# A convolution by transform on eight cores: who forms the bases of the pair units' input transform

## The chip, the cores and the metric

One Trainium2 chip, eight NeuronCores. Each core has TensorE (matrix products), VectorE, ScalarE, GpSimd (POOL) and SyncE (SP), which run their own instruction streams in order and meet at semaphores; DMAs move data beside them. Each core computes one image of a batch of eight with the same program. The metric is the device time of the slowest core in microseconds, as the median over runs.

## The reference

A group normalisation (32 groups of 8 channels, over 80 x 80 positions), then a 3 x 3 convolution from 256 to 256 channels whose weights are W0 plus a low-rank part, then the residual:

```
x = x + conv3x3(groupnorm(x), W0) + 2.0 * einsum("or,brhw->bohw", lora_B, conv3x3(groupnorm(x), lora_A))
# x: (8, 256, 80, 80) float32, stride 1, padding 1
```

## The kernel before

The 256 channels are two blocks of 128 partitions (c = 0, 1). The 80 rows are two halves of 40, each of ten tiles of four output rows. Along the rows the convolution is done by a transform with six evaluation points: for each tile, six rows of x are combined into one transformed row per point, matrix products with transformed filters give one product row per point, and these are combined into four output rows.

The points are taken in pairs, each pair in each half a **unit**: `UNITS` lists six, in the order ends of half 0, ends of half 1, pair A of half 0, pair A of half 1, pair B of half 0, pair B of half 1 (units 0 to 5). For a unit s and a block c the steps are:

- `start_transform` (L738, VectorE): the base `common` = scalar times the near rows plus the far rows, both from `xs`, the centred input. For the pair units (2 to 5) one instruction of 1,600 elements per partition makes the bases of both points.
- `end_transform` (VectorE): `t_rows` from `common`. For ends one instruction (L754), for a pair two, plus and minus (L761, L764). It raises `t_ready`.
- `round_hi` (L450, ScalarE): the float16 high part of the scaled `t_rows` into `u`; `round_lo` (L774, VectorE): the float16 remainder.
- `product` (L986, TensorE): for each of the four products (two points, two blocks of output channels) the sums over input blocks, three taps and hi/lo parts. A product fills two of the eight PSUM banks, so a unit fills all eight.
- `evacuate` (L472, L470, ScalarE): a product from PSUM to `prod`, which raises `prod_ready`. A product of the next unit waits for the evacuation of the same product before it writes that bank. In unit 1 TensorE goes through all four products for input block 0, then all four for block 1.
- `add_pair`, `add_half_pair` (VectorE): the products are added into the output rows in `xs`; SP stores them.

The filters are prepared meanwhile: `filter_step` (L576, VectorE) forms a pair's point filters, `round_w` (L436, ScalarE) and `lo_w` (L710, VectorE) split them into float16 parts.

There are one buffer `common` and one `t_rows` per block, and two buffers `u`. The order of each engine's work is written out by hand in its block of the program. On ScalarE, behind the normalisation: `round_hi(1, 0)`, then for each unit the four evacuations, for unit 0 `round_hi(1, 1)` and four `round_w`, and `round_hi(s + 2, c)`. On VectorE, transforms run ahead of the products: those of unit 2 come ahead of the loop over units, those of units 3 and 4 in its first two rounds, those of unit 5 behind the additions of unit 2. POOL has only constants and halo copies at the start.

Of the kernel before, what the change touches and what calls it, by code (L numbers as in the profile page):

```python
# [16 lines left out]
ALU = mybir.AluOpType  # L17
ACT = mybir.ActivationFunctionType
# [9 lines left out]
NC = CH // P  # L28
# [29 lines left out]
A2, B2 = PA * PA, PB * PB  # L58
POINT_NORM = [A2 * B2] + [2 * A2 * (A2 - B2)] * 2 + [2 * B2 * (B2 - A2)] * 2 + [1.0]
ENDS, PAIR_A, PAIR_B = (0, 5), (1, 2), (3, 4)  # L60
UNITS = [(0, ENDS), (1, ENDS), (0, PAIR_A), (1, PAIR_A), (0, PAIR_B), (1, PAIR_B)]
UNIT_SLOTS = ((4, 5), (2, 3), (0, 1), (0, 1), (4, 5))
LAST = len(UNITS) - 1
# [35 lines left out]
PRODUCTS = [(k, co) for k in range(2) for co in range(NC)]  # L99
LAST_PRODUCTS = [(k, co) for co in range(NC) for k in range(2)]  # L100
FIRST_BY_HALF = 4

# [8 lines left out]
def build(nc, x, w0t, lora_t, out):  # L113
# [3 lines left out]
    with ExitStack() as ctx:  # L117
        def sb(name, shape, dt):
            return ctx.enter_context(nc.sbuf_tensor(name, shape, dt))

        def sem(name):
            return ctx.enter_context(nc.semaphore(name))
# [8 lines left out]
        common = sb("common", [P, NC, HALF_TILES, 2, W], F32)  # L131
# [88 lines left out]
        t_ready = sem("t_ready")  # L220
# [4 lines left out]
        prod_ready = sem("prod_ready")  # L225
        mix_ready = sem("mix_ready")
        y_done = sem("y_done")

        def quarter(c, q):

            r0 = 1 + q % 2 * QUARTER_ROWS
            return xs[:, q // 2, c, r0:r0 + QUARTER_ROWS, :].rearrange("p h w -> p (h w)")
# [5 lines left out]
        def products_of(s):  # L238

            return LAST_PRODUCTS if s >= FIRST_BY_HALF else PRODUCTS  # L240

        def two_rows(half, c, r0, tiles, k=None):

            start = 0 if r0 < 2 else 2
            rows = xs[:, half, c, start:start + HALF_ROWS, :].rearrange("p (t r) w -> p t r w", r=TILE_ROWS)
            if k is not None:
                return rows[:, tiles, r0 - start + k, :]
            return rows[:, tiles, r0 - start:r0 - start + 2, :].rearrange("p t r w -> p t (r w)")

        def both_points(rows, k=None):  # L250

            return rows.rearrange("p t k w -> p t (k w)") if k is None else rows[:, :, k, :]
# [11 lines left out]
        def tiles_of(g):  # L264

            return slice(0, HALF_TILES) if g is None else slice(g * G_TILES, (g + 1) * G_TILES)

        def done(s, c, g=None):

            return NG * (NC * s + c) + (NG if g is None else g + 1)  # L270
# [80 lines left out]
        def _(pool):  # L351
# [34 lines left out]
            copy_halo(0)  # L386
            copy_halo(1)

        @block.scalar
        def _(act):  # L390
            def take_stats(c, n, between=lambda: None):
# [37 lines left out]
            def round_w(n):  # L429
                if n < FOLDED:  # L430

                    act.wait_ge(merged, MERGES * (n // 2 + 1))
                else:

                    act.wait_ge(g_ready, (n - FOLDED) // NC + 1)
                nc.scalar.activation(w_part(w_hi, n), g_tile(n), ACT.Identity, scale=w_scale[:]).then_inc(whi_ready, 1)  # L436
# [7 lines left out]
            def round_hi(s, c, g=None):  # L444
                if s >= 2:

                    act.wait_ge(pe_done, PRODS * (s - 1))

                act.wait_ge(t_ready, done(s, c, g))
                nc.scalar.activation(flat(u[:, s % 2, c, 0, tiles_of(g)]), flat(t_rows[:, c, tiles_of(g)]),  # L450
                                     ACT.Identity, scale=row_scale[:, c:c + 1]
                                     ).then_inc(hi_ready, NG if g is None else 1)
# [10 lines left out]
            def evacuate(s, k, co):  # L463

                j = UNITS[s][1][k]
                act.wait_ge(pe_done, PRODS * s + products_of(s).index((k, co)) + 1)
                src = ps[:, bank_of(k, co):bank_of(k, co) + 2, 0:G_COLS]
                dst = prod[:, co, UNIT_SLOTS[s][k], :].rearrange("p (g n) -> p g n", g=NG)
                if j not in SHARE_OF:
                    nc.scalar.activation(dst, src, ACT.Identity, scale=evac_scale[:, j:j + 1]).then_inc(prod_ready, 1)  # L470
                else:
                    nc.scalar.activation(dst, src, ACT.Identity, scale=evac_scale[:, j:j + 1],  # L472
                                         bias=bias[:, SHARE_OF[j], co:co + 1]).then_inc(prod_ready, 1)


            act.wait_ge(consts_ready, CONSTS)
            nc.scalar.activation(root_first[:], eps_tiny[:], ACT.Sqrt)
            act.wait_ge(tables_ready, len(MEAN_SHARES) + NJ + 2 * TILE_ROWS)
# [34 lines left out]
            for c in range(NC):  # L513
                mean_shares(c)
            round_hi(1, 0)

            act.wait_ge(evac_ready, 1)
            act.wait_ge(bias_ready, NC)
            for s in range(LAST):
                if s == 3:  # L520

                    act.wait_ge(y_done, Y_A0)
                if s == 4:

                    act.wait_ge(y_done, Y_ENDS_0)
                for k, co in products_of(s):
                    evacuate(s, k, co)
                if s == 0:
                    round_hi(1, 1)
                    for n in range(FOLDED, FOLDED + 2 * NC):  # L530
                        round_w(n)
                if s + 2 < len(UNITS):
                    for c in range(NC):
                        round_hi(s + 2, c)
                if s == 1:
                    for n in range(FOLDED + 2 * NC, len(W_ORDER)):
                        round_w(n)

        @block.vector
        def _(dve):  # L540
# [177 lines left out]
            def start_transform(s, c, g=None, k=None):  # L718


                (half, pair), tiles, count = UNITS[s], tiles_of(g), NG if g is None else 1
                if s == 0 and c == 0:
                    dve.wait_ge(pads_zero, 2)


                if s == 0 and g == 0:
                    dve.wait_ge(dve_centred, c + 1)
                    if c == 1:
                        dve.wait_ge(act_centred, 3)
                elif s == 0:  # L730
                    dve.wait_ge(act_centred, (1, 4)[c])
                elif half == 1:
                    dve.wait_ge(act_centred, (5, 7)[c])
                if s >= 1:

                    dve.wait_ge(t_ready, done(s - 1, c))
                near, far, scalar = {PAIR_A: (1, 3, -B2), PAIR_B: (1, 3, -A2), ENDS: (2, 4, -(A2 + B2))}[pair]
                nc.vector.scalar_tensor_tensor(out=both_points(common[:, c, tiles], k),  # L738
                                               in0=two_rows(half, c, near, tiles, k), scalar=scalar,
                                               in1=two_rows(half, c, far, tiles, k), op0=ALU.mult, op1=ALU.add  # L740
                                               ).then_inc(*((base_first, 1) if k == 0 else (base_ready, count)))

            def end_transform(s, c, g=None, k=None):

                (half, pair), tiles, count = UNITS[s], tiles_of(g), NG if g is None else 1
                if k == 0:
                    dve.wait_ge(base_first, c + 1)
                else:
                    dve.wait_ge(base_ready, done(s, c, g))
                if s >= 1:  # L750

                    dve.wait_ge(lo_ready, done(s - 1, c))
                if pair == ENDS:
                    nc.vector.scalar_tensor_tensor(out=both_points(t_rows[:, c, tiles], k),  # L754
                                                   in0=two_rows(half, c, 0, tiles, k), scalar=A2 * B2,
                                                   in1=both_points(common[:, c, tiles], k),
                                                   op0=ALU.mult, op1=ALU.add
                                                   ).then_inc(*((t_first, 1) if k == 0 else (t_ready, count)))
                else:
                    p = PA if pair == PAIR_A else PB  # L760
                    nc.vector.scalar_tensor_tensor(out=t_rows[:, c, :, 0, :], in0=common[:, c, :, 0, :], scalar=p,  # L761
                                                   in1=common[:, c, :, 1, :], op0=ALU.mult, op1=ALU.add
                                                   ).then_inc(t_ready, 1)
                    nc.vector.scalar_tensor_tensor(out=t_rows[:, c, :, 1, :], in0=common[:, c, :, 0, :], scalar=-p,  # L764
                                                   in1=common[:, c, :, 1, :], op0=ALU.mult, op1=ALU.add
                                                   ).then_inc(t_ready, 1)

            def transform(s, c, g=None):
                start_transform(s, c, g)
                end_transform(s, c, g)  # L770

            def round_lo(s, c, g=None):
# [313 lines left out]
```

## Time and profile before

| | us |
|---|---|
| median of 3 runs (range) | 189.44 (189.14 to 189.45) |
| the profiled execution, its own time | 188.69 |
| its span, first to last instruction, slowest core (core 3) | 186.9 |
| spans of the eight cores | 185.3 to 186.9 |
| TensorE busy (share of the span) | 169.5 (91%) |
| VectorE busy | 166.5 (89%) |
| ScalarE busy | 83.0 (44%) |
| POOL busy | 3.5 (2%) |

The profile is of core 3. Loads, statistics and filter preparation fill the first 30 us; unit 0's products begin at 32.42 us, and from 46.84 us TensorE runs without a break to its last product. PE is TensorE's matmul stream, PEld its weight loads, DVE VectorE, ACT ScalarE. In tables of instructions the first column is the start, the second the time from the first start to the last end of the merged instructions, and a bracket gives the engine's idle time before them and what ended it. The granted clock (PEclk) is a share of TensorE's 2.4 GHz.

### The profile page before, as it was taken

The page shows a single profiled execution, that of the slowest core. Times are in us where ns is not written, and L with a number is a line of the kernel's source. Part 1 is how long each engine was busy: PE and PEld are TensorE (multiplying, and loading weights), DVE is VectorE, ACT ScalarE, POOL GpSimd, SP SyncE. Part 2 cuts the span into 40 slices and gives each one's busy share as a digit, 9 for nine tenths or more (in the row PEclk, how much of TensorE's full clock was granted, in tenths as well). Part 3 has the DMA queues.
Part 4 walks back from the last instruction along what each step waited for, and adds up shares of the span by engine and source line. Part 5 has one row for each costly group of instructions (what it writes and reads, how often), then busy time and mean ns, then how long its engine had stood idle before and what let it go on. Part 6 is the DMA issues. An engine that isn't in the chain of part 4 may idle for free.

```text
span 186.9 us, 2353 instructions; the slowest of 8 cores (185.3 to 186.9 us)
## 1 busy us (share of the span) xinstructions
PE 169.5 (91%) x936; PEld 96.4 (52%) x936; DVE 166.5 (89%) x204; ACT 83.0 (44%) x90; POOL 3.5 (2%) x43
## 2 busy tenths in 40 slices
PE   7855917999999999999999999999999999999980
PEld 4312314455555555555555555555555555555570
DVE  3063998899999999999999999999999999999982
ACT  3838887797769564634374080014550111000000
POOL 5000001000000000000000000000000000000000
PEclk9955555699999999999999999999999999999999
DMA  3999998000000000000000000000000000664727
GB/s 74 274 293 330 325 350 290 10 0 0 2 0 0 4 0 0 0 4 0 0 0 4 0 0 2 0 4 0 0 0 0 4 0 0 260 263 182 307 107 288
DMA packets 2938, 15.76 MB, mean 84 GB/s; under 512 B 344, under 2 KB 352, under 8 KB 2528
## 3 DMA queue, kind: packets, MB, share of 16 engines
q1 hardware_dynamic: 2928, 15.62, 24.0%
q8 instruction: 7, 0.11, 0.2%
q14 instruction: 3, 0.02, 0.0%
HBM read 9.07 MB, written 6.55 MB: 84 GB/s over the span
## 4 chain that ended last, share of the span: by engine, by line
PE 72%; DVE 15%; DMA 5%; issue 2%; ACT 2%; SPq 1%; POOL 0%; DVEq 0%; POOLq 0%
PE ps L986 70%; DMA w_full<-w0t_dram 5%; DVE stats L585 4%; DVE xs L935 2%; DVE common L738 1%; DVE t_rows L754 1%; ACT w_lo L414 1%; DVE w_full L556 1%; PE ps L960 1%; DVE w_lo L710 1%; DVE xs L682 1%; ACT u L460 1%; DVE u L774 1%; SPq L307 0%; PE ps L970 0%
## 5 line engine op out<-in xcount | busy, mean ns | idle before, releaser
L986 PE MATMUL ps<-u,w_hi 128*128 128x395 f16 (+3 forms) x588 | 104.7, 333 | 1.5 <-ACT u L460 1.5
L986 PEld LDWEIGHTS ps<-u,w_hi 128*128 128x128 f16 x588 | 57.5, 99 | 44.2 <-issue 3.4
L986 PE MATMUL ps<-u,w_lo 128*128 128x395 f16 (+3 forms) x294 | 53.9, 329 | 0.0
L986 PEld LDWEIGHTS ps<-u,w_lo 128*128 128x128 f16 x294 | 28.6, 98 | 20.2
L472 ACT ACTIVATE prod<-ps,bias,evac_scale 128x800 f32<-128x800 f32 x16 | 15.5, 1013 | 28.1 <-PE ps L986 15.1
L450 ACT ACTIVATE u<-t_rows,row_scale 128x1600 f16<-128x1600 f32 (+1 forms) x12 | 18.2, 1516 | 13.2 <-DVE t_rows L764 9.6
L774 DVE SCALAR_TENSOR_TENSOR u<-t_rows,row_scale,u 128x1600 f16<-128x1600 f32 (+1 forms) x14 | 22.7, 1642 | 1.2 <-ACT u L460 0.7
L738 DVE SCALAR_TENSOR_TENSOR common<-xs 128x1600 f32<-128x1600 f32 (+2 forms) x16 | 22.5, 1403 | 0.0
L556 DVE SCALAR_TENSOR_TENSOR w_full<-ps,w_full 128x512 f32<-128x512 f32 (+1 forms) x10 | 6.0, 632 | 9.9 <-ACT w_lo L414 8.9
L960 PE MATMUL ps<-common 16*128 16x512 f32 (+1 forms) x20 | 12.9, 811 | 0.7 <-DMA common<-lora_dram 0.7
L804 DVE SCALAR_TENSOR_TENSOR xs<-prod,xs 128x800 f32<-128x800 f32 x12 | 11.2, 984 | 0.0
L470 ACT ACTIVATE prod<-ps,evac_scale 128x800 f32<-128x800 f32 x4 | 3.7, 928 | 16.3 <-PE ps L986 16.3
L836 DVE TENSOR_TENSOR xs<-prod,xs 128x1600 f32<-128x1600 f32 x6 | 10.8, 1822 | 0.1
L427 ACT ACTIVATE xs<-xs,neg_mean 128x1600 f32<-128x1600 f32 (+2 forms) x7 | 10.7, 1539 | 0.1
L935 DVE SCALAR_TENSOR_TENSOR xs<-ps,evac_scale,xs 128x400 f32<-128x400 f32 (+2 forms) x20 | 9.3, 542 | 0.6 <-PE ps L986 0.6
L960 PEld LDWEIGHTS ps<-common 16*128 16x128 f32 (+1 forms) x20 | 5.1, 262 | 6.8 <-issue 5.4
L761 DVE SCALAR_TENSOR_TENSOR t_rows<-common 128x800 f32<-128x800 f32 x8 | 7.9, 993 | 0.3
L585 DVE BATCH_NORM_STATS2 stats<-xs 128x6 f32<-128x400 f32 x16 | 8.1, 562 | 0.0
L436 ACT ACTIVATE w_hi<-w_full,w_scale 128x768 f16<-128x768 f32 x8 | 7.2, 924 | 1.8 <-DVE w_full L576 1.7
L754 DVE SCALAR_TENSOR_TENSOR t_rows<-xs,common 128x400 f32<-128x400 f32 (+2 forms) x8 | 7.9, 987 | 0.1
L925 DVE SCALAR_TENSOR_TENSOR xs<-ps,evac_scale,xs 128x800 f32<-128x800 f32 x8 | 7.8, 1045 | 0.1
L764 DVE SCALAR_TENSOR_TENSOR t_rows<-common 128x800 f32<-128x800 f32 x8 | 7.9, 985 | 0.0
(93 smaller groups left out, 99.7 us busy)
## 6 DMA issues: line engine op xcount, KB each, us to landing
xs<-x_dram SPq DMA_DIRECT2D x6, 800.0 KB, 17.8
out_dram<-xs SPq DMA_DIRECT2D x3, 1600.0 KB, 5.7
xs<-x_dram SPq DMA_DIRECT2D x4, 400.0 KB, 19.7
w_full<-w0t_dram SPq DMA_DIRECT2D x2, 768.0 KB, 7.8
out_dram<-xs SPq DMA_DIRECT2D x1, 800.0 KB, 3.6
w_full<-w0t_dram SPq DMA_DIRECT2D x2, 384.0 KB, 8.8
out_dram<-xs SPq DMA_DIRECT2D x1, 480.0 KB, 3.6
out_dram<-xs SPq DMA_DIRECT2D x1, 320.0 KB, 3.1
```

Of the source, the lines that this page charges most:

```text
L427: nc.scalar.activation(rows, rows, ACT.Identity, bias=neg_mean[:, c:c + 1]).then_inc(act_centred, 1)
L450: nc.scalar.activation(flat(u[:, s % 2, c, 0, tiles_of(g)]), flat(t_rows[:, c, tiles_of(g)]), ACT.Identity, scale=row_scale[:, c:c + 1]).t ...
L472: nc.scalar.activation(dst, src, ACT.Identity, scale=evac_scale[:, j:j + 1], bias=bias[:, SHARE_OF[j], co:co + 1]).then_inc(prod_ready, 1)
L585: nc.vector.bn_stats(stats[:, c, at:at + 2, :].rearrange("p n k -> p (n k)"), quarter(c, q)[:, piece * PIECE:(piece + 1) * PIECE]).then_in ...
L738: nc.vector.scalar_tensor_tensor(out=both_points(common[:, c, tiles], k), in0=two_rows(half, c, near, tiles, k), scalar=scalar, in1=two_ro ...
L754: nc.vector.scalar_tensor_tensor(out=both_points(t_rows[:, c, tiles], k), in0=two_rows(half, c, 0, tiles, k), scalar=A2 * B2, in1=both_poi ...
L774: nc.vector.scalar_tensor_tensor(out=flat(u[:, s % 2, c, 1, tiles_of(g)]), in0=flat(t_rows[:, c, tiles_of(g)]), scalar=row_scale[:, c:c + ...
L804: nc.vector.scalar_tensor_tensor(out=y, in0=plane(part[:, co, :]), scalar=scalar, in1=y, op0=ALU.mult, op1=ALU.add).then_inc(y_done, 1)
L836: nc.vector.tensor_tensor(y, part.rearrange("p c (t w) -> p c t w", w=W), y, ALU.add).then_inc(y_done, 1)
L935: nc.vector.scalar_tensor_tensor(out=y, in0=src, scalar=evac_scale[:, at + row:at + row + 1], in1=y, op0=ALU.mult, op1=ALU.add).then_inc(y ...
L960: nc.tensor.matmul(ps[:, n % 8, 0:cols], lora[0:rows, at:at + P], lora_bb[0:rows, 0:cols], start=True, stop=True).then_inc(delta_ready, 1)
L986: return nc.tensor.matmul(plane(ps[:, bank_of(k, co) + bank, 0:(t1 - t0) * W])[:, :, o0:o1], w[:, ci, UNITS[s][1][k], kw, co * P:(co + 1) ...
```

## The change

For the pair units VectorE no longer makes `common`. ScalarE writes the scaled near rows into it (`scale_near`, one activation per unit and block), and POOL then issues a DMA that adds the far rows to it in place (`accum_op=ALU.add`); `end_transform` waits for that DMA. `common` can be written once the transform of the unit before has read it, so `scale_near(s, c)` waits for `t_ready` of unit s - 1, block c. Units 0 and 1 are as before.

```
+DMA_BASES = 2
+BASE_ROWS = {PAIR_A: (1, 3, -B2), PAIR_B: (1, 3, -A2), ENDS: (2, 4, -(A2 + B2))}
...
@@ @block.gpsimd, behind the halo copies
+            for s in range(DMA_BASES, len(UNITS)):
+                half, pair = UNITS[s]
+                for c in range(NC):
+                    pool.wait_ge(near_scaled, NC * (s - DMA_BASES) + c + 1)
+                    nc.gpsimd.dma_start(both_points(common[:, c]), two_rows(half, c, BASE_ROWS[pair][1], tiles_of(None)),
+                                        accum_op=ALU.add).then_inc(far_added[c], 16)
...
@@ @block.scalar
+            def scale_near(s, c):
+                half, pair = UNITS[s]
+                near, _, scalar = BASE_ROWS[pair]
+                act.wait_ge(t_ready, done(s - 1, c))
+                nc.scalar.activation(both_points(common[:, c]), two_rows(half, c, near, tiles_of(None)),
+                                     ACT.Identity, scale=scalar).then_inc(near_scaled, 1)
...
             round_hi(1, 0)
+            for c in range(NC):
+                scale_near(2, c)
...
-                for k, co in products_of(s):
+                for n, (k, co) in enumerate(products_of(s)):
                     evacuate(s, k, co)
+                    if n < NC and 1 <= s < LAST - 2:
+                        scale_near(s + 3, n)
                 if s == 0:
                     round_hi(1, 1)
                     for n in range(FOLDED, FOLDED + 2 * NC):
                         round_w(n)
+                if s == 0:
+                    for c in range(NC):
+                        scale_near(3, c)
                 if s + 2 < len(UNITS):
...
@@ @block.vector, end_transform
+                elif s >= DMA_BASES:
+                    dve.wait_ge(far_added[c], 16 * (s - DMA_BASES + 1))
                 else:
                     dve.wait_ge(base_ready, done(s, c, g))
...
             def transform(s, c, g=None):
-                start_transform(s, c, g)
+                if s < DMA_BASES:
+                    start_transform(s, c, g)
                 end_transform(s, c, g)
```

The order of ScalarE's work around the evacuations of units 0 and 1, before (L450 is `round_hi`, L472 `evacuate`, L436 `round_w`):

```order
L450 ACTIVATE u<-t_rows,row_scale 128x1600 [waits t_ready]
L472 ACTIVATE prod<-ps,bias,evac_scale 128x800 [waits pe_done,bias_ready,evac_ready]
L472 ACTIVATE prod<-ps,bias,evac_scale 128x800 [waits pe_done] x3
L450 ACTIVATE u<-t_rows,row_scale 128x1600 [waits t_ready]
L436 ACTIVATE w_hi<-prod,w_scale 128x768 [waits g_ready] x4
L450 ACTIVATE u<-t_rows,row_scale 128x1600 [waits t_ready,pe_done] x2
L472 ACTIVATE prod<-ps,bias,evac_scale 128x800 [waits pe_done] x4
```

and the same place now (`round_hi` is L465, `evacuate` L487, `round_w` L451, `scale_near` L496):

```order
L465 ACTIVATE u<-t_rows,row_scale 128x1600 [waits t_ready]
L496 ACTIVATE common<-xs 128x1600 [waits t_ready] x2
L487 ACTIVATE prod<-ps,bias,evac_scale 128x800 [waits pe_done,bias_ready,evac_ready]
L487 ACTIVATE prod<-ps,bias,evac_scale 128x800 [waits pe_done] x3
L465 ACTIVATE u<-t_rows,row_scale 128x1600 [waits t_ready]
L451 ACTIVATE w_hi<-prod,w_scale 128x768 [waits g_ready] x4
L496 ACTIVATE common<-xs 128x1600 [waits t_ready] x2
L465 ACTIVATE u<-t_rows,row_scale 128x1600 [waits t_ready,pe_done] x2
L487 ACTIVATE prod<-ps,bias,evac_scale 128x800 [waits pe_done]
L496 ACTIVATE common<-xs 128x1600 [waits t_ready]
L487 ACTIVATE prod<-ps,bias,evac_scale 128x800 [waits pe_done]
```

Two scalings, each with a wait on `t_ready`, now stand ahead of the evacuations of unit 0, two ahead of `round_hi` of unit 2, and one behind each of the first two evacuations of unit 1.

The order of VectorE's work from the last transform of unit 1 to the transforms of unit 2, before (L576 is `filter_step`, L774 `round_lo`):

```order
L754 SCALAR_TENSOR_TENSOR t_rows<-xs,common 128x1600 [waits lo_ready,base_ready]
L576 SCALAR_TENSOR_TENSOR prod<-w_full 128x2x768 [waits merged]
L774 SCALAR_TENSOR_TENSOR u<-t_rows,row_scale,u 128x1600 [waits hi_ready]
L576 SCALAR_TENSOR_TENSOR prod<-w_full,prod 128x2x768 [waits g_step]
L576 SCALAR_TENSOR_TENSOR prod<-w_full,prod 128x2x768 [waits g_ready]
L738 SCALAR_TENSOR_TENSOR common<-xs 128x1600 [waits t_ready]
L761 SCALAR_TENSOR_TENSOR t_rows<-common 128x10x80 [waits lo_ready,base_ready]
L764 SCALAR_TENSOR_TENSOR t_rows<-common 128x10x80
L738 SCALAR_TENSOR_TENSOR common<-xs 128x1600 [waits t_ready]
```

and now:

```order
L786 SCALAR_TENSOR_TENSOR t_rows<-xs,common 128x1600 [waits lo_ready,base_ready]
L606 SCALAR_TENSOR_TENSOR prod<-w_full 128x2x768 [waits merged]
L807 SCALAR_TENSOR_TENSOR u<-t_rows,row_scale,u 128x1600 [waits hi_ready]
L606 SCALAR_TENSOR_TENSOR prod<-w_full,prod 128x2x768 [waits g_step]
L606 SCALAR_TENSOR_TENSOR prod<-w_full,prod 128x2x768 [waits g_ready]
L793 SCALAR_TENSOR_TENSOR t_rows<-common 128x10x80 [waits lo_ready,far_added0]
L796 SCALAR_TENSOR_TENSOR t_rows<-common 128x10x80
L793 SCALAR_TENSOR_TENSOR t_rows<-common 128x10x80 [waits lo_ready,far_added1]
```

The two instructions on `common` are gone, and the transforms wait for `far_added`, the DMA's semaphore.

## Rows read from the trace of the kernel before

**Rows 1.** The page, part 1: busy us (share of the span) xinstructions.
```profile
PE 169.5 (91%) x936; PEld 96.4 (52%) x936; DVE 166.5 (89%) x204; ACT 83.0 (44%) x90; POOL 3.5 (2%) x43
```

**Rows 2.** The chain of waits in order of time: start us, us, what.
```profile
49.15 129.30 PE ps L986 x762
```

**Rows 3.** Windows: stretch, us, busy PE, PEld, DVE, ACT, POOL, granted clock, DMA, GB/s.
```profile
59.32:83.72 24.40, 24.40 (x145) 14.10 (x144) 24.13 (x19) 13.75 (x13) 0.00 (x0) 1.00 0.01 1
83.72:108.12 24.40, 24.40 (x145) 14.10 (x144) 24.23 (x19) 10.63 (x10) 0.00 (x0) 1.00 0.00 1
```

**Rows 4.** Timeline of TensorE: start us, us, engine, line, operation, operands, count.
```profile
59.32 2.20 PE L986 MATMUL ps<-u,w_hi 128*128 128x400 f16 x12
...
102.02 4.23 PE L986 MATMUL ps<-u,w_hi 128*128 128x400 f16 x24
106.09 2.20 PE L986 MATMUL ps<-u,w_lo 128*128 128x400 f16 x12
```

**Rows 5.** VectorE's groups from 59 to 178 us: count | busy us, mean ns | idle.
```profile
L738 DVE SCALAR_TENSOR_TENSOR common<-xs 128x1600 f32<-128x1600 f32 x8 | 14.6, 1819 | 0.0
...
L761 DVE SCALAR_TENSOR_TENSOR t_rows<-common 128x800 f32<-128x800 f32 x8 | 7.9, 993 | 0.3
```

**Rows 6.** ScalarE's groups over the span.
```profile
L450 ACT ACTIVATE u<-t_rows,row_scale 128x1600 f16<-128x1600 f32 x10 | 16.3, 1627 | 11.6 <-DVE t_rows L764 9.6 <-DVE t_rows L754 1.9
L472 ACT ACTIVATE prod<-ps,bias,evac_scale 128x800 f32<-128x800 f32 x16 | 15.5, 1013 | 28.1 <-PE ps L986 15.1 <-DVE xs L804 12.9
...
L427 ACT ACTIVATE xs<-xs,neg_mean 128x1600 f32<-128x1600 f32 x4 | 6.4, 1612 | 0.0
```

**Rows 7.** Timeline of ScalarE around the evacuations of unit 0.
```profile
56.38 1.63 ACT L450 ACTIVATE u<-t_rows,row_scale 128x1600 f16<-128x1600 f32 x1 [1.91 <-DVE t_rows L754]
58.08 3.75 ACT L472 ACTIVATE prod<-ps,bias,evac_scale 128x800 f32<-128x800 f32 x4
```

**Rows 8.** Timeline of VectorE in the same stretch.
```profile
54.46 1.82 DVE L754 SCALAR_TENSOR_TENSOR t_rows<-xs,common 128x1600 f32<-128x1600 f32 x1
...
59.92 1.82 DVE L754 SCALAR_TENSOR_TENSOR t_rows<-xs,common 128x1600 f32<-128x1600 f32 x1
...
63.58 1.89 DVE L774 SCALAR_TENSOR_TENSOR u<-t_rows,row_scale,u 128x1600 f16<-128x1600 f32 x1 [0.17 <-ACT u L450]
65.38 3.54 DVE L576 SCALAR_TENSOR_TENSOR prod<-w_full,prod 128x1536 f32<-128x1536 f32 x2
...
76.17 3.80 DVE L710 SCALAR_TENSOR_TENSOR w_lo<-prod,w_scale,w_hi 128x768 f16<-128x768 f32 x4
```

**Rows 9.** Windows of TensorE, core 3: stretch, us, busy (count), granted clock, DMA share, GB/s.
```profile
9.00:12.00 3.00, 2.99 (x5) 0.50 0.91 263
...
35.00:36.00 1.00, 1.00 (x4) 0.52 0.00 0
36.00:37.00 1.00, 1.00 (x7) 1.00 0.07 16
```

**Rows 10.** Timeline of TensorE on core 3 before 40 us.
```profile
5.40 6.58 PE L960 MATMUL ps<-common 16*128 16x512 f32 x12 [0.69 <-DMA common<-lora_dram]
...
32.42 5.95 PE L986 MATMUL ps<-u,w_hi 128*128 128x400 f16 x24 [1.15 <-ACT u L460]
```

**Rows 11.** The same on core 4, unit 0's first matmuls.
```profile
31.07 6.47 PE L986 MATMUL ps<-u,w_hi 128*128 128x400 f16 x24 [1.15 <-ACT u L460]
```

**Rows 12.** Timeline of TensorE on core 2, behind a gap.
```profile
46.91 1.19 PE L986 MATMUL ps<-u,w_hi 128*128 128x400 f16 x6 [1.48 <-ACT u L460]
```

**Rows 13.** Window of TensorE on core 2 around that gap's end, columns as in rows 9.
```profile
46.00:48.00 2.00, 1.09 (x6) 1.00 0.00 0
```

**Rows 14.** The page, part 6: DMA issues, KB each, median us from issue to landing.
```profile
xs<-x_dram SPq DMA_DIRECT2D x6, 800.0 KB, 17.8
out_dram<-xs SPq DMA_DIRECT2D x3, 1600.0 KB, 5.7
...
out_dram<-xs SPq DMA_DIRECT2D x1, 800.0 KB, 3.6
```

More of the change, by code:

```diff
@@ L227, in build @@
         y_done = sem("y_done")
+        near_scaled = sem("near_scaled")
+        far_added = [sem(f"far_added{c}") for c in range(NC)]
         def quarter(c, q):
@@ L736, in start_transform @@
                     dve.wait_ge(t_ready, done(s - 1, c))
-                near, far, scalar = {PAIR_A: (1, 3, -B2), PAIR_B: (1, 3, -A2), ENDS: (2, 4, -(A2 + B2))}[pair]
+                near, far, scalar = BASE_ROWS[pair]
                 nc.vector.scalar_tensor_tensor(out=both_points(common[:, c, tiles], k),
```

## The prediction

> **What bounds the kernel now.** I read the page's busy shares first: TensorE 91% and VectorE 89% of the span, so either could pace it [rows 1]. The chain of waits decides between them: one unbroken run of 762 matmuls from 49.15 us lasts 129.3 us, to the last drain [rows 2]. The windows cut at the unit boundaries confirm it: in each of the units that I cut out TensorE is busy for 24.40 of 24.40 us at the full granted clock, VectorE for about 24.1 and ScalarE for 10 to 14 [rows 3]. Those matmuls are not slowed by hidden waits: 24 of up to 400 columns start 4.07 us apart (102.02 to 106.09), 170 ns each, against 167 ns for 400 columns at 2.4 GHz [rows 4]. VectorE is full, but its results arrive ahead of need. So work taken from VectorE inside 59 to 178 us buys nothing by itself, while anything that makes TensorE wait is paid in full.
>
> **What the change removes.** Eight `start_transform` instructions of 1.82 us, 14.6 us of VectorE time [rows 5]. All lie beside TensorE's unbroken run: worth 0.
>
> **What it adds on ScalarE.** Eight `scale_near` activations. The nearest row is the in-place centring, float32 to float32 on 1,600 elements: 1.61 us [rows 6]. That is 12.9 us, and ScalarE has idle time in every unit [rows 3]. The length is covered; the place is not. ScalarE works in order, and `scale_near(2, 0)` and `scale_near(2, 1)` stand between `round_hi(1, 0)` and the evacuation of unit 0. The second one waits for t_ready of unit 1, block 1.
>
> Before, `round_hi(1, 0)` starts at 56.38 and the four evacuations follow at 58.08 [rows 7]; TensorE begins unit 1 at 59.32 without a gap, because its first product has its banks free by then [rows 4]. All eight banks are in use, so it cannot start elsewhere. Now:
> - VectorE finishes the unit-1 transform of block 1 at 59.92 + 1.82 = 61.74; nothing ahead of it changes [rows 8].
> - ScalarE's handoff takes 0.10 (54.46 + 1.82 = 56.28, start at 56.38) [rows 7, 8]. `scale_near(2, 1)` runs from 61.84 to 63.45. (`scale_near(2, 0)` has run before, at 58.0 to 59.6.)
> - The first evacuation takes 1.01 [rows 6]: 64.46. With a like handoff TensorE starts unit 1 at 64.5 instead of 59.32: **5.2 us** of idle array.
>
> Queued behind the same wait are the other evacuations and `round_hi(1, 1)`; who waits for those is checked below.
>
> **The clock.** A gap of 5.2 us may also cost the clock. What rows show: granted clock 0.50 (1.2 GHz) from 9 us on, where the array ran only products of 16 rows; still 0.52 in 35 to 36 us, over 3 us into unit 0's dense products, and 1.00 (2.4 GHz) from 36 us [rows 9, 10]. In that recovery 24 matmuls took 5.95 us on core 3 and 6.47 on core 4, against 4.23 at the full clock: 1.7 and 2.2 us lost [rows 4, 10, 11]. In the other direction core 2 had an idle gap of 1.48 us with the clock at 1.00 around its end [rows 12, 13]. The coming gap is over three times the longest that I see survived, and the slowest of eight cores sets the time, so one core that falls is enough. I take 1.7 us; ends 0 and 2.2.
>
> The Trainium skill (TensorE: Matmul & The Clock Gate, section Part 1: The HAM clock gate) says that an idle array falls back to half its clock and that sustained activity releases it; the rows agree on the release (5.95 against 4.23 us), and none shows a fall out of a pure idle gap, so by that rule the sum keeps the 1.7 us.
>
> **The DMAs on POOL.** Eight accumulating DMAs of 800 KB in 640-byte pieces; POOL's queue is otherwise empty this late. No row shows such a DMA. Nearest rows: an 800 KB store in 3.6 us, one of 1,600 KB in 5.7, and the loads at 17.8, queued behind each other [rows 14]. The accumulation reads two operands and writes one, in shorter pieces; I take 6 to 8 us, nearest to the 1,600 KB store, and keep 3.6 and 17.8 as ends. Slack for L us each, one after another:
> - Units 2 and 3 share the queue, the first DMA at 59.6; the fourth lands at 59.6 + 4L if L is large. It releases the two t_rows halves (0.99 each), `scale_near(4, 1)` (1.61) and the third evacuation of unit 1 (1.01), 4.6 us together [rows 5, 6]. TensorE, at its new pace, wants that bank at 64.5 + 1.7 + 24.4 + 12.2 = 102.8. So 4L < 38.6, **L < 9.6 us** is free.
> - Alone, unit 2's two DMAs (59.6 + 2L) must land 7.7 us (t_rows 2.0, a scaling 1.6, two `round_hi` 3.3, an evacuation 1.0) ahead of 90.6: L < 11.6.
> - Unit 4's and 5's have more room.
> At 6 to 8 us the DMAs cost 0.
>
> **Who else is late by the new wait.** `round_hi(1, 1)` ends at 63.45 + 3.75 + 1.63 = 68.8, so VectorE's `round_lo(1, 1)` moves from 63.58 to 68.9 and ends at 70.8 [rows 6 to 8]; TensorE wants block 1 of unit 1 at 64.5 + 12.2 = 76.7: 5.9 us spare. VectorE's next steps (two filter steps, 3.54) reach 74.3, and the transforms of unit 2, now without 2 x 1.82, end near 78.0. ScalarE then reaches the first evacuation of unit 1 near 84, wanted at 90.6. From there VectorE has less to do per unit than before, so no later wait of TensorE appears.
>
> **The sum.** The profiled execution: span 186.9 + 5.2 + 1.7 = 193.8 us, its own time 188.69 + 6.9 = 195.6. The runs' median of 189.44 lies 0.75 above that execution; on it, 189.44 + 6.9 = **196.3 us**.
>
> **Rivals.**
> 1. *The clock stays up.* For it: 1.48 us of idle time left it alone [rows 12, 13]. Against: 5.2 us is far longer, and eight cores must all escape. 189.44 + 5.2 = 194.6 us.
> 2. *The DMAs become the wait.* For it: no row prices them, and 640-byte pieces by a software queue may be slow. Decides from L = 9.6. At L = 12, the third product of unit 2 waits until 59.6 + 48 + 4.6 = 112.2 instead of 102.8, 9.4 us more: 205.7 us or, as the delay repeats in unit 4, some 215. At 17.8 it passes 225. A variant: VectorE holds off POOL's descriptor work, so that a DMA starts only when VectorE itself waits for it. In unit 3 that is at 78.0 + 3.8 (four `lo_w`) + 3.8 (two `round_lo`) = 85.6 [rows 8]; two DMAs of 8 us then land at 101.6, + 4.6 = 106.2 against 102.8, 3.4 us more: 199.7 us.
> The Trainium skill (SBUF — State Buffer, section SBUF: two separate sides) warns of this: GpSimd writes such descriptors through a port pair that some VectorE operations lock; it names two-port modes, and this trace cannot show which of its operations do so.
> 3. *VectorE paces after all (faster).* At 24.1 of 24.4 us busy it could be the hidden clock of TensorE [rows 3]. If waits for its roundings sat unseen between matmuls, 14.6 us less of work would be worth up to that, less the 5.2: 189.44 - 9.4 = 180.0 us. It decides from 6.9 us of hidden waits on. Against: 170 ns per matmul at 2.4 GHz leaves 3 ns each, some 2 us in 762 [rows 2, 4].
> 4. *The wait is already met.* If the transform of unit 1, block 1 were done by 56.4, the scalings would delay the evacuation by little and the time stays at 189.4. VectorE would have to be 5 us earlier in front of the change, and nothing there moves.
>
> **How the numbers follow.** Forecast (stall and clock, DMAs free) 0.55; clock stays up 0.20; DMAs late 0.20; VectorE paces 0.02; wait met 0.03. A measurement of this kernel tells about 0.2% from no change. Low end: 194.6 less 0.4 for the spread of runs, 194.2. High end: 200, which takes in 2.2 us of clock loss (196.8), a longer recovery, and the mild variant of late DMAs (199.7); beyond it lie the DMAs of 12 us and more, some 0.13. Faster 0.02, same 0.03, slower 0.95.
>
> **What would show it.** In the new trace: TensorE idle from 59.3 to about 64.5 with ScalarE's evacuation as its releaser; ScalarE's first near activation of the second block starting right behind VectorE's last unit-1 transform; a granted clock of 0.50 for 3 to 4 us behind the gap on most cores; no second gap up to the end; VectorE idle by some 5 us ahead of `round_lo(1, 1)`. Wrong it would be by further TensorE gaps in units 2 and 4 whose releaser is an evacuation behind a near scaling (late DMAs), or by a first matmul of unit 1 still at 59.3.

## The result and the profile after

| | us |
|---|---|
| before, median of 4 runs beside the changed kernel (range) | 189.29 (189.07 to 189.45) |
| changed, median of 4 runs (range) | 196.4 (196.25 to 196.99) |
| ratio (95% interval) | 1.038 (1.0363 to 1.0397) |
| the profiled execution, its own time; span of its slowest core (core 0) | 196.44; 194.3 |
| spans of the eight cores | 193.0 to 194.3 |

In some executions, whatever the kernel, the cores of one die run slower, and ratios are taken without these; the kernels below for units 3 to 5, without bases and with doubled DMAs were measured twice, since the first time (201.21, 196.97 and 215.17 us) the kernel before itself took 197.2 us on that chip, and the numbers given below are the second ones.

The change costs 7.1 us; the prediction said 6.9. The page of the changed kernel, columns as in [rows 1] and, further down, as in [rows 6] and [rows 14]:

```profile
PE 172.3 (89%) x936; PEld 97.3 (50%) x936; DVE 152.3 (78%) x196; ACT 93.7 (48%) x98; POOL 17.7 (9%) x51
...
PEclk9855555899999589999999999999999999999998
...
L496 ACT ACTIVATE common<-xs 128x1600 f32<-128x1600 f32 x8 | 12.3, 1533 | 15.8 <-DVE t_rows L796 13.4
L401 POOL DMA_DIRECT2D common<-xs x8 | 13.6, 1701 | 67.3 <-ACT common L496 67.2
...
common<-xs POOLq DMA_DIRECT2D x8, 800.0 KB, 8.4
```

VectorE is 14.2 us less busy than in [rows 1], which is what the change was to take from it, and the span is longer all the same. The fourteenth of the forty slices of PEclk has a dip to 5. The same line of the kernel before has none there:

```profile
PEclk9955555699999999999999999999999999999999
```

That is the place to look at. The chain of waits there (start us, us, what) tells who ended last:

```profile
60.12 1.83 DVE t_rows L786
...
61.97 0.04 ACT common L496
...
63.42 1.01 ACT prod L487
...
64.47 121.77 PE ps L1019 x702
```

In [rows 2] TensorE's unbroken run reached back to 49.15 us. Now it begins at 64.47, and in front of it stand VectorE's last transform of unit 1, the near scaling that waited for it, and the first evacuation of unit 0. TensorE's timeline on the same core, the answer to [rows 4]:

```profile
57.49 2.20 PE L1019 MATMUL ps<-u,w_lo 128*128 128x400 f16 x12
64.47 4.18 PE L1019 MATMUL ps<-u,w_hi 128*128 128x400 f16 x12 [4.79 <-ACT prod L487]
68.44 1.88 PE L1019 MATMUL ps<-u,w_lo 128*128 128x400 f16 x6
70.16 2.20 PE L1019 MATMUL ps<-u,w_hi 128*128 128x400 f16 x12
```

At the full clock twelve matmuls take 2.03 us from start to start (24 take 4.07 in [rows 4]), so unit 1 could have begun at 59.52; it begins 4.95 us later. Its first twelve then take 4.18 us instead of 2.20. The windows of the same core, all engines, columns as in [rows 3]:

```profile
59.52:64.47 4.95, 0.17 (x1) 0.00 (x1) 4.09 (x3) 2.61 (x4) 2.47 (x2) 0.85 0.54 71
64.47:91.51 27.04, 27.04 (x144) 14.94 (x145) 18.26 (x16) 17.29 (x15) 5.89 (x4) 0.90 0.88 109
77.80:85.00 7.20, 7.20 (x44) 4.20 (x43) 7.20 (x6) 5.55 (x4) 3.35 (x2) 1.00 0.87 111
```

Unit 1 lasts 27.04 us instead of 24.40 [rows 3] with TensorE busy throughout: 2.64 us are the clock (0.90 on the mean). On the other cores it lasts 25.70 to 26.79, so this part is 1.3 to 2.6 us by core; core 1 has

```profile
64.18 3.49 PE L1019 MATMUL ps<-u,w_hi 128*128 128x400 f16 x12 [4.79 <-ACT prod L487]
...
89.88 4.23 PE L1019 MATMUL ps<-u,w_hi 128*128 128x400 f16 x24
```

ScalarE's timeline (core 0), to be laid beside [rows 7]:

```profile
56.58 1.63 ACT L465 ACTIVATE u<-t_rows,row_scale 128x1600 f16<-128x1600 f32 x1 [1.91 <-DVE t_rows L786]
58.11 1.52 ACT L496 ACTIVATE common<-xs 128x1600 f32<-128x1600 f32 x1
61.97 1.54 ACT L496 ACTIVATE common<-xs 128x1600 f32<-128x1600 f32 x1 [2.34 <-DVE t_rows L786]
63.42 3.73 ACT L487 ACTIVATE prod<-ps,bias,evac_scale 128x800 f32<-128x800 f32 x4
67.03 1.63 ACT L465 ACTIVATE u<-t_rows,row_scale 128x1600 f16<-128x1600 f32 x1
...
93.30 1.54 ACT L496 ACTIVATE common<-xs 128x1600 f32<-128x1600 f32 x1 [2.67 <-DVE t_rows L796]
94.74 1.91 ACT L487 ACTIVATE prod<-ps,bias,evac_scale 128x800 f32<-128x800 f32 x2
```

The scaling at 61.97 is the place: 2.34 us of waiting and 1.54 of work stand ahead of the evacuations. VectorE's timeline, beside [rows 8]:

```profile
60.12 1.82 DVE L786 SCALAR_TENSOR_TENSOR t_rows<-xs,common 128x1600 f32<-128x1600 f32 x1
...
68.77 1.88 DVE L807 SCALAR_TENSOR_TENSOR u<-t_rows,row_scale,u 128x1600 f16<-128x1600 f32 x1 [5.16 <-ACT u L465]
...
86.26 0.99 DVE L793 SCALAR_TENSOR_TENSOR t_rows<-common 128x800 f32<-128x800 f32 x1 [1.22 <-DMA common<-xs]
...
91.37 0.99 DVE L793 SCALAR_TENSOR_TENSOR t_rows<-common 128x800 f32<-128x800 f32 x1 [3.22 <-DMA common<-xs]
```

and POOL's, which issued unit 2's second DMA (63.82) and unit 3's two:

```profile
63.82 1.68 POOL L401 DMA_DIRECT2D common<-xs  x1 [2.05 <-ACT common L496]
77.79 3.48 POOL L401 DMA_DIRECT2D common<-xs  x2 [12.29 <-ACT common L496]
```

VectorE now waits, 5.16 us for `round_hi(1, 1)` and 4.4 us for the two DMAs of unit 3, and ScalarE in its turn waits for VectorE (2.67 us at 93.30). None of it reaches TensorE, which has no gap behind 64.47.

### The profile page after: what moved, and what is told of

Its sections match the earlier page's. It is cut to its first block, busy times and chain, and to the rows that moved or that the text cites. A ratio compares the mean times of both kernels' runs of the same rounds, so it can differ in the third digit from the quotient of the medians.

```text
span 194.3 us, 2353 instructions; the slowest of 8 cores (193.0 to 194.3 us)
## 1 busy us (share of the span) xinstructions
PE 172.3 (89%) x936; PEld 97.3 (50%) x936; DVE 152.3 (78%) x196; ACT 93.7 (48%) x98; POOL 17.7 (9%) x51
## 4 chain that ended last, share of the span: by engine, by line
PE 63%; DVE 5%; issue 2%; ACT 1%; DVEq 0%; ACTq 0%
PE ps L1019 63%; DVE xs L968 2%; DVE t_rows L786 2%; DVE common L768 1%; ACT prod L487 1%; DVE u L807 0%; DVEq L122 0%; ACT common L496 0%; DVEq L806 0%; ACTq L464 0%
## 5 line engine op out<-in xcount | busy, mean ns | idle before, releaser
L1019 PE MATMUL ps<-u,w_hi 128*128 128x395 f16 (+3 forms) x588 | 106.5, 337 | 6.5 <-ACT prod L487 4.8
L1019 PE MATMUL ps<-u,w_lo 128*128 128x395 f16 (+3 forms) x294 | 54.6, 333 | 0.0
L487 ACT ACTIVATE prod<-ps,bias,evac_scale 128x800 f32<-128x800 f32 x16 | 15.5, 1009 | 19.3 <-DVE xs L837 13.1
L496 ACT ACTIVATE common<-xs 128x1600 f32<-128x1600 f32 x8 | 12.3, 1533 | 15.8 <-DVE t_rows L796 13.4
L401 POOL DMA_DIRECT2D common<-xs x8 | 13.6, 1701 | 67.3 <-ACT common L496 67.2
L465 ACT ACTIVATE u<-t_rows,row_scale 128x1600 f16<-128x1600 f32 (+1 forms) x12 | 17.7, 1510 | 3.5 <-DVE t_rows L786 3.5
L793 DVE SCALAR_TENSOR_TENSOR t_rows<-common 128x800 f32<-128x800 f32 x8 | 7.9, 988 | 4.4 <-DMA common<-xs 4.4
L869 DVE TENSOR_TENSOR xs<-prod,xs 128x1600 f32<-128x1600 f32 x6 | 10.8, 1820 | 0.1
L740 DVE SCALAR_TENSOR_TENSOR w_lo<-w_full,w_scale,w_hi 128x768 f16<-128x768 f32 x8 | 7.7, 1007 | 2.8 <-ACT w_hi L451 2.8
```

Source lines behind the costliest of these rows:

```text
L401: nc.gpsimd.dma_start(both_points(common[:, c]), two_rows(half, c, BASE_ROWS[pair][1], tiles_of(None)), accum_op=ALU.add).then_inc(far_add ...
L496: nc.scalar.activation(both_points(common[:, c]), two_rows(half, c, near, tiles_of(None)), ACT.Identity, scale=scalar).then_inc(near_scale ...
L869: nc.vector.tensor_tensor(y, part.rearrange("p c (t w) -> p c t w", w=W), y, ALU.add).then_inc(y_done, 1)
L1019: return nc.tensor.matmul(plane(ps[:, bank_of(k, co) + bank, 0:(t1 - t0) * W])[:, :, o0:o1], w[:, ci, UNITS[s][1][k], kw, co * P:(co + 1) ...
```

## The experiments

My theory: the whole loss is one wait at one place (`scale_near(2, 1)` for VectorE, in front of unit 0's evacuations) plus what the idle array costs in clock; formation of the bases on ScalarE and DMAs is free otherwise, and so was it on VectorE. Each part is tried alone. The kernel before ran beside each: 188.99 us with the first four, 189.01 with the later ones.

**The wait alone**, in the kernel before, with no other part of the change:

```
             round_hi(1, 0)
 
+            act.wait_ge(t_ready, done(1, NC - 1))
             act.wait_ge(evac_ready, 1)
```

> The kernel before with one wait added on ScalarE ahead of the evacuations of unit 0, for t_ready of unit 1, block 1; no scaling and no DMA. Theory (the place of the wait costs): the evacuation starts at 61.8 instead of 58.1, so TensorE starts unit 1 some 3.4 us late; with a clock that stays up 189.3 + 3.4 = 192.7 us, with one that falls on some core up to 1.7 to 2.6 us more, 194.4 to 195.3. Rival (the added scalings or the DMAs cost): 189.3, unchanged.

Measured: 194.71 us (193.66 to 195.09), ratio 1.029 (1.026 to 1.0319). TensorE's timelines of core 1 and of core 5:

```profile
62.59 2.21 PE L987 MATMUL ps<-u,w_hi 128*128 128x400 f16 x12 [3.36 <-ACT prod L472]
```

```profile
63.29 4.18 PE L987 MATMUL ps<-u,w_hi 128*128 128x400 f16 x12 [3.33 <-ACT prod L472]
```

One line with nothing moved makes some three quarters of the loss (0.029 of 0.038). The gap is shorter than the changed kernel's by about the scaling itself (3.36 us idle against 4.79; the scaling takes 1.45 up to the start of the evacuation). The same gap left the clock up on cores 1, 3 and 4 (spans 188.6 to 190.4 us) and let it fall on the other five (191.3 to 193.2); the windows of core 5 (TensorE alone: stretch, us, busy, granted clock, DMA share, GB/s) show the fall inside the gap, which ends at 63.29, and the late return:

```profile
60.00:62.00 2.00, 0.00 (x0) 0.99 0.00 0
62.00:64.00 2.00, 0.71 (x3) 0.50 0.00 0
64.00:66.00 2.00, 2.00 (x8) 0.50 0.04 8
66.00:68.00 2.00, 2.00 (x8) 0.50 0.00 0
68.00:70.00 2.00, 2.00 (x11) 0.80 0.00 0
```

The fall can also come behind the gap: on core 0 unit 1 starts at 63.46, and the granted clock is 1.00 up to 64.5 and 0.50 from there.

**The wait moved, all else of the change kept.** Unit 2's scalings go behind evacuations of unit 0:

```
-            for c in range(NC):
-                scale_near(2, c)
...
                     evacuate(s, k, co)
+                    if s == 0 and n in (0, 2):
+                        scale_near(2, n // 2)
```

> The changed kernel with the two scalings for unit 2 moved behind the first and the third evacuation of unit 0; all eight scalings and DMAs stay. Theory: no gap ahead of unit 1, no fall of the clock; the shifted pace brings the scalings between the evacuations of unit 1 close to TensorE's need: 189.3 to 190.3 us. Rival (DMAs or ScalarE's added work cost the 7 us): near 196.

Measured: 189.43 us (189.41 to 189.67), ratio 1.0031 (1.0019 to 1.0043). Two moved instructions bring the ratio from 1.038 to 1.0031, 6.6 us. The 0.3% (0.6 us) that is left is no gap of TensorE: on the slowest core it is busy for 119.9 of the 119.9 us from 60.1 on, at the full clock. From unit 0's first product to the end that core takes 154.4 us (33.20 to 187.6), and the slowest core of the kernel before 154.5 (32.42 to 186.9 [rows 10]): in the profiled execution what is longer lies ahead of unit 0. Whether it does in the others, and what it is, stays open. A further version also puts unit 4's scalings behind all four evacuations of unit 1:

```
-                    if n < NC and 1 <= s < LAST - 2:
+                    if n < NC and s == 2:
                         scale_near(s + 3, n)
+                if s == 1:
+                    for c in range(NC):
+                        scale_near(4, c)
```

> As the run with the scalings for unit 2 moved, and those for unit 4 also moved, behind all four evacuations of unit 1. Theory: no TensorE gap from unit 0 on, 189.3 us, the same as before within 0.2%: 14.6 us less VectorE work buys nothing. Rival (VectorE paces in part): clearly under 189. Rival (DMAs disturb TensorE): over 190.

Measured: 189.3 us, ratio 1.0012 (0.9998 to 1.0025), not to be told from the kernel before. Its interval overlaps that of the version above.

**Only units 3 to 5 on the new way** (`DMA_BASES = 3`, no scaling ahead of unit 0's evacuations):

> The kernel with only units 3 to 5 on the new way (DMA_BASES = 3): VectorE makes unit 2's bases as before, nothing stands ahead of unit 0's evacuations. Run again since the first runs of it were disturbed. Theory (the whole loss is the wait for t_ready of unit 1 ahead of unit 0's evacuations): no gap ahead of unit 1, and the time of the kernel before, 188.9 to 189.9 us. Rival (the accumulating DMAs or the scalings between the evacuations of unit 1 cost something by themselves): a gap of TensorE ahead of unit 3 or 5, and 191 us or more.

Measured: 189.17 us, ratio 1.0005 (0.9996 to 1.0014). TensorE's timeline on its slowest core runs through the place:

```profile
57.98 2.20 PE L1016 MATMUL ps<-u,w_lo 128*128 128x400 f16 x12
60.02 2.20 PE L1016 MATMUL ps<-u,w_hi 128*128 128x400 f16 x12
```

Six of the eight bases, their DMAs (8.5 us to land) and their scalings between the evacuations are free to within 0.14%.

**The bases left out** of the kernel before (no `start_transform` for units 2 to 5, and no wait for its result):

```
                 if k == 0:
                     dve.wait_ge(base_first, c + 1)
-                else:
+                elif s < 2:
                     dve.wait_ge(base_ready, done(s, c, g))
...
             def transform(s, c, g=None):
-                start_transform(s, c, g)
                 end_transform(s, c, g)
```

> The kernel before without the eight instructions that make the pair units' bases (their transforms read what lies in the buffer: this part of the computation is left out, so its output is not the reference's). It prices what the change can win at most. Run again since the first runs of it were disturbed. Theory (TensorE sets the time from 49 us on, VectorE's 14.6 us lie beside it): 189.0 to 189.6 us, as before. Rival (VectorE paces part of the kernel): 180 to 187 us.

Measured: 188.89 us, ratio 0.9993 (0.9977 to 1.001), with VectorE at

```profile
PE 168.7 (90%) x936; PEld 96.0 (51%) x936; DVE 152.3 (81%) x196; ACT 82.7 (44%) x90; POOL 3.7 (2%) x43
```

14.2 us of VectorE's work are gone, and the time is the same [rows 1]. Forming the bases elsewhere had nothing to win: by the interval 0.23% at most.

**The clock's share.** The gap of the changed kernel stays, but TensorE works in it: products of zeros into PSUM columns that nothing reads.

```
+            for _ in range(GAP_PRODUCTS):
+                mm = nc.tensor.matmul(ps[:, 1, G_COLS:512], warm[:, 0:P], warm[:, P:P + 512 - G_COLS],
+                                      start=True, stop=True)
+            mm.then_inc(gap_filled, 1)
...
+                    if s == 0 and n == 3:
+                        act.wait_ge(gap_filled, 1)
                     evacuate(s, k, co)
```

First with 56 products:

> The changed kernel with 56 products of zeros (112 columns, into columns of a bank that nobody reads) put between units 0 and 1 on TensorE, which fill the gap without shortening it. Theory: the gap of 5 us stays, the clock stays up, unit 1 takes 24.4 us: 196.4 less the clock's share of 1.3 to 2.6, 193.8 to 195.1 us. Rival (the fall of the clock is recorded but costs nothing): 196.4.

Measured: 196.11 us, ratio 1.037 (1.035 to 1.039). It didn't tell the theories apart, because the fill was too short: 56 products took 2.92 us, and 1.8 to 2.0 us of idle time were left. The clock still fell on cores 0, 4, 5, 6 and 7, within 1.1 us after unit 1 had begun, and not on 1, 2 and 3. So again with 92:

> The changed kernel with 92 products of zeros of 112 columns, at the 52 ns that one took in the run with 56 of them some 4.8 us of work, between unit 0's last product and unit 1's first, into columns that nothing reads; the last evacuation of unit 0 waits for them. TensorE waits as long as in the changed kernel but is not idle. Theory (about 2 us of the loss are matmuls at half clock behind the gap, on top of its 4.95 us): the clock stays at 1.00, unit 1's first twelve products take 2.20 us and not 4.18, every core starts unit 2 1.3 to 2.6 us earlier, and the time is 193.8 to 195.1 us. Rival (the clock's fall costs nothing that counts, or has another cause than the idle engine): 196.2 to 196.6 us.

Measured: 194.78 us, ratio 1.0298 (1.0272 to 1.0323). TensorE's timeline on its slowest core, core 5:

```profile
59.41 4.69 PE L1059 MATMUL ps<-warm 128*128 128x112 f16 x92
64.36 2.21 PE L1023 MATMUL ps<-u,w_hi 128*128 128x400 f16 x12 [0.26 <-ACT prod L489]
```

and its windows over gap and unit 1:

```profile
59.41:64.36 4.95, 4.69 (x93) 1.00 0.54 73
64.36:88.77 24.41, 24.41 (x144) 1.00 0.89 111
```

Unit 1 starts as late as in the changed kernel (4.95 us) and then takes 24.41 us, on all eight cores, against 25.70 to 27.04. The two ratios differ by 0.0082, 1.55 us of 189.01, with about 0.6 either way when the half-widths of their intervals (0.0017 and 0.0025) are added in squares. That is the clock's price by the runs; in the profiled executions it is 1.3 to 2.6 us by core. What stays, 5.6 us (5.1 to 6.1), is the gap of 4.95 and some 0.6 more, the size of what the moved wait left over.

**The DMAs twice.** A second accumulating DMA of the same size into a spare buffer, which POOL zeroes once at the start, ahead of each base's own:

```
                     pool.wait_ge(near_scaled, NC * (s - DMA_BASES) + c + 1)
+                    if s + c > DMA_BASES:
+                        pool.wait_ge(spare_added, 16 * (NC * (s - DMA_BASES) + c))
+                    nc.gpsimd.dma_start(both_points(spare[:]), two_rows(half, c, BASE_ROWS[pair][1], tiles_of(None)),
+                                        accum_op=ALU.add).then_inc(spare_added, 16)
```

> The changed kernel with a second accumulating DMA of the same size ahead of each base's own, into a spare buffer, so that a base lands about twice as late. Run again since the first runs of it were disturbed. Theory (the DMAs of the changed kernel lie inside a slack of some 9.6 us each, one after another): now past it; TensorE waits ahead of units 2 to 4 for evacuations that stand behind waiting ScalarE instructions, 205 to 215 us. Rival (the transfers are hidden whatever they take): 196 to 197 us.

Measured: 210.53 us, ratio 1.112 (1.1091 to 1.1149). The bases land 14.3 us after issue instead of 8.4. TensorE's timeline on core 7 behind unit 1:

```profile
93.59 4.24 PE L1028 MATMUL ps<-u,w_hi 128*128 128x400 f16 x24 [1.57 <-ACT prod L496]
...
100.57 4.24 PE L1028 MATMUL ps<-u,w_hi 128*128 128x400 f16 x24 [0.71 <-ACT prod L496]
...
112.74 6.80 PE L1028 MATMUL ps<-u,w_hi 128*128 128x400 f16 x24 [5.90 <-ACT prod L496]
```

and ScalarE's, just ahead of the last of these:

```profile
110.24 1.54 ACT L505 ACTIVATE common<-xs 128x1600 f32<-128x1600 f32 x1 [9.73 <-DVE t_rows L805]
111.69 1.91 ACT L496 ACTIVATE prod<-ps,bias,evac_scale 128x800 f32<-128x800 f32 x2
```

VectorE's timeline shows the landing that both waited for:

```profile
108.31 0.99 DVE L802 SCALAR_TENSOR_TENSOR t_rows<-common 128x800 f32<-128x800 f32 x1 [10.28 <-DMA common<-xs]
```

Late bases do reach TensorE, by the way that the prediction described: landing (108.31), two t_rows halves, a scaling, an evacuation, and TensorE at 112.74: 4.43 us, against 4.6 in the prediction. Three gaps of 8.2 us and a second fall of the clock (24 matmuls in 6.80 us) make 10.8 of the 14.0 us beyond the changed kernel. Two smaller parts can be read on the same core: the first fall of the clock costs 1.2 us more (unit 1 takes 27.04 us, 25.88 in the changed kernel), and behind TensorE's last product lie 7.2 us where the changed kernel has 5.4. The chain of waits runs through VectorE from 136.5 us to the end there: with bases this late VectorE's additions end last. Ahead of unit 4 TensorE waits for an evacuation by at most 0.7 us more (0.4 to 0.7 on cores 1 to 3).

## Why the prediction was right, and where it missed

- **The sum, 6.9 us against 7.1.** The place and the two terms are right, but that the total came so close is in part luck: the gap was 0.25 us shorter than forecast and the clock's share 1.55 us by the runs (0.6 either way) where 1.7 was forecast, while some 0.6 us that no term had came on top.
- **What bounds the kernel; the removed work is worth 0.** Right: 188.89 us without the bases.
- **The wait, 5.2 us.** Right in place, mechanism and releaser; 4.95 us measured. The handoff from VectorE took 0.03 us (61.94 to 61.97) where I took 0.10, and the scaling 1.45 up to the start of the evacuation where I took the centring's 1.61.
- **The clock, 1.7 us, ends 0 and 2.2.** Right in kind: it fell on all eight cores, and filling the gap gave back 1.55 us. The upper end was too low: cores 0, 4 and 2 lost 2.6, 2.4 and 2.3. The price came from a recovery at unit 0's start, in which 24 matmuls lost 1.7 to 2.2 us; behind the gap the clock stayed at 0.50 for 2.5 to 5.2 us by core, where 3 to 4 were forecast (on core 0, 18 matmuls that need 3.05 us took from 64.47 to 70.16). The rows now show the fall out of a pure idle gap that the rule of the Trainium skill (TensorE: Matmul & The Clock Gate, section Part 1: The HAM clock gate) told of.
- **The DMAs are free.** Right in sum, mis-sized and wrongly modelled. I took 6 to 8 us; they need 8.4 from issue to landing, and the two of unit 3 together 13.5 (77.79 to about 91.3). The step "the fourth lands at 59.6 + 4L" is the one that failed: the queue does not run back to back. Unit 3's scalings wait for VectorE's transforms of unit 2, so its DMAs are issued only at 77.79. The fourth landing, some 91.3 us, falls near the 59.6 + 4 x 8 = 91.6 of the wrong model by chance. The slack that counts is read behind it: the third evacuation of unit 1 is done at 95.7, and TensorE wants its bank at 91.51 + 12.2 = 103.7, 8 us later; the second evacuation has the least, 7.0 us (done at 90.63, wanted at 97.61). Doubling the DMAs used that up and cost 14 us more, against 9.4 to 19 forecast for L = 12; that the delay would repeat in unit 4 came true only by those 0.4 to 0.7 us on three cores.
- **Who else is late.** `round_lo(1, 1)` started at 68.77 (68.9 forecast); the transforms of unit 2 ended at 77.7 (78.0); the first evacuation of unit 1 began at 82.56 (84). No TensorE wait came of it. VectorE's own waits for unit 3's DMAs, 4.4 us, were not foreseen and cost nothing.
- **The rivals.** Clock stays up: no core of the changed kernel's profiled execution did it, though three did in the shorter gap of the wait alone. VectorE holds off POOL's descriptor work: between 77.80 and 85.00 VectorE was busy 7.20 of 7.20 us while the DMA engines were busy at 0.87 and moved 111 GB/s, and POOL issued two DMAs in 3.48 us at 77.79, while the one at 63.82, with VectorE idle, took 1.68; so it did not. The warning of the Trainium skill (SBUF — State Buffer, section SBUF: two separate sides) concerns two-port modes of VectorE; the operations that ran there did not hold up POOL's issues or transfers. VectorE paces: refuted by the kernel without bases. Wait met: refuted by the gap.

## What to carry to other kernels

An engine that works in order pays for the place of an instruction, not for its length: here eight activations of 1.5 us cost 0.1 to 0.3% where they were well placed, and 3.8% with one of them, which waits 2.34 us, in front of the instructions that empty PSUM. Before work is moved off a busy engine, ask whether anyone waits for that engine (a kernel without the work answers it in one run); then look at what each moved instruction waits for and what stands behind it. A gap of the array costs its length and, on the cores where the clock falls, the slow matmuls behind it: here 4.95 us and 1.3 to 2.6 more.

## What the hardware showed that I had not expected

- Of gaps between 1.8 and 3.4 us of idle array some let the clock fall and others not, on different cores of one run: 5 of 8 cores fell with 1.8 to 2.0 us left idle behind the 56 products of zeros, 5 of 8 with 3.3 us, all 8 with 4.8. In the first case all five fell only after the matmuls had started again (up to 1.1 us), in the second two of the five (0.5 and 1.0 us). In the kernel before a gap of 1.48 us on core 2 [rows 12] left it at 1.00.
- An accumulating DMA of 800 KB from SBUF to SBUF in 640-byte pieces took 8.4 us to land, over twice the 3.6 of a store of that size [rows 14], and occupied POOL for 1.70 us per issue.
- The DMAs cost TensorE nothing: with the gap filled, unit 1 took 24.41 us with the DMA engines busy at 0.89, against 24.40 at 0.01 in [rows 3].
